# A selective-scan decoder: the input products of three of sixteen states made on GpSimd in SBUF and copied to PSUM by ScalarE

## The diff under test

For the states 1, 4 and 12 of each stage the B row is spread in the bank CC, in turn with the C rows, and ScalarE copies it to a tile BS in SBUF. GpSimd multiplies delta*u by it into a ring of two tiles DBS, which lie where two of the six decay tiles were, and ScalarE copies each group's product to DBU once the group's scan of the state before is done. VectorE makes no products for these states; the B row of the next state that it does make them for is spread one state earlier. The product of state 1 is made in the stage before, ahead of GpSimd's last product with C there.

```diff
@@ -47,8 +47,22 @@
 BCROWS = 2 * NST
 
 
-DA_RING, H_RING, G_RING, CS_RING, EXP_AHEAD = 6, 4, 8, 4, 3
+DA_RING, H_RING, G_RING, CS_RING, EXP_AHEAD = 4, 4, 8, 4, 3
 YSUM_LAG = 2
+
+
+POOL_B = (1, 4, 12)
+VEC_B = [n for n in range(NST) if n not in POOL_B]
+NPB, NVB, DBS_RING = len(POOL_B), len(VEC_B), 2
+B_ROW_AT = {1: -2, 4: 1, 12: 9}
+DBS_AT = {1: -1, 4: 2, 12: 10}
+
+
+def rows_at(n):
+    return [("c", n + 1)] * (0 <= n + 1 < NST) + [("b", m) for m in POOL_B if B_ROW_AT[m] == n]
+
+
+ROWS = [r for n in range(-2, NST - 1) for r in rows_at(n)]
 ARENA = 19968
 
 RT_SHIFT, RT_STEPS = 3, 12
@@ -177,6 +191,10 @@
         wout1 = sb("wout1", [P, P + 1])
         wqkvo = sb("wqkvo", [P, 4 * P])
 
+        BS = sb("BS", [P, HALF])
+        DBS = [ffw_flat[:, (DA_RING * CH + CS_RING + k * CH) * HALF:(DA_RING * CH + CS_RING + (k + 1) * CH) * HALF].rearrange("p (c t) -> p c t", c=CH)
+               for k in range(DBS_RING)]
+
         ident = const[:, C_ID:C_ID + P]
         mean_w = const[:, C_MEAN:C_MEAN + P]
         centre_w = const[:, C_CENTRE:C_CENTRE + P]
@@ -269,6 +287,7 @@
         wconv_ready = sem("wconv_ready")
         b_ready, c_ready, cs_ready, da_ready = sem("b_ready"), sem("c_ready"), sem("cs_ready"), sem("da_ready")
         dbu_ready, scan_done, g_ready, ysum_done = sem("dbu_ready"), sem("scan_done"), sem("g_ready"), sem("ysum_done")
+        dbs_ready = sem("dbs_ready")
         pe_out, vec_fin = sem("pe_out"), sem("vec_fin")
         gt_tok, gt_masked, gt_sum, gt_evac = sem("gt_tok"), sem("gt_masked"), sem("gt_sum"), sem("gt_evac")
         ln_xc, ln_sq, ln_var, ln_log, ln_rstd, ln_out = (sem(f"ln_{x}") for x in ("xc", "sq", "var", "log", "rstd", "out"))
@@ -283,6 +302,21 @@
 
         def T(s, n):
             return s * NST + n
+
+        def VB_(s, n):
+            return s * NVB + VEC_B.index(n)
+
+        def PB_(s, n):
+            return s * NPB + POOL_B.index(n)
+
+        def ROW(s, kind, n):
+            return s * len(ROWS) + ROWS.index((kind, n))
+
+        def placed_vec(j):
+            return 2 * T(j // NVB, VEC_B[j % NVB]) + 2 if j >= 0 else 0
+
+        def placed_pool(j):
+            return 2 * T(j // NPB, POOL_B[j % NPB]) + 2 if j >= 0 else 0
 
         def wait(eng, s, v):
             if v <= 0:
@@ -402,14 +436,29 @@
 
             def spread_b(s, n, h):
 
-                wait(pe, dbu_ready, 2 * T(s, n))
+                wait(pe, dbu_ready, placed_vec(VB_(s, n) - 1))
                 if n == 0:
                     pe.wait_ge(vec_prep, vec_step(s, "bc_lo"))
                 mm(BB, bc_sel[:, n * P:(n + 1) * P], parts[h][:], start=True, stop=True).then_inc(b_ready, 1)
 
-            def spread_c(s, n, h):
-                wait(pe, cs_ready, T(s, n))
-                mm(CC, bc_sel[:, (NST + n) * P:(NST + n + 1) * P], parts[h][:], start=True, stop=True).then_inc(c_ready, 1)
+            def spread_row(s, kind, n, h):
+                wait(pe, cs_ready, ROW(s, kind, n))
+                k = NST + n if kind == "c" else n
+                mm(CC, bc_sel[:, k * P:(k + 1) * P], parts[h][:], start=True, stop=True).then_inc(c_ready, 1)
+
+            def spread(s, n, h, nxt):
+
+                if n < 0:
+                    spread_b(s, 0, h)
+                elif n in VEC_B and n != VEC_B[-1]:
+                    spread_b(s, VEC_B[VEC_B.index(n) + 1], h)
+                elif n == NST - 1 and nxt is not None:
+                    spread_b(s + 1, 0, 1 - h)
+                for kind, m in rows_at(n):
+                    spread_row(s, kind, m, h)
+                if nxt is not None:
+                    for kind, m in rows_at(n - NST):
+                        spread_row(s + 1, kind, m, 1 - h)
 
             def skip(s, h, layer):
 
@@ -463,15 +512,11 @@
 
                 o = 1 - h
                 if lead:
-                    spread_b(s, 0, h)
-                    spread_c(s, 0, h)
+                    for kind, m in rows_at(-2):
+                        spread_row(s, kind, m, h)
+                    spread(s, -1, h, None)
                 for n in range(NST):
-                    if n + 1 < NST:
-                        spread_b(s, n + 1, h)
-                        spread_c(s, n + 1, h)
-                    elif nxt is not None:
-                        spread_b(s + 1, 0, o)
-                        spread_c(s + 1, 0, o)
+                    spread(s, n, h, nxt)
                     if fin and n < YSUM_LAG:
                         ysum(s - 1, NST - YSUM_LAG + n)
                     if n == PE_AT["skip"]:
@@ -809,10 +854,21 @@
                     last = A(o, d, ACT.Exp, scale=negA[h][:, c * NST + n:c * NST + n + 1])
                 last.then_inc(da_ready, 1)
 
-            def copy_c(s, n):
-                act.wait_ge(c_ready, T(s, n) + 1)
-                wait(act, g_ready, T(s, n) - CS_RING + 1)
-                A(CS[n % CS_RING], CC, ACT.Identity).then_inc(cs_ready, 1)
+            def copy_row(s, kind, n):
+                act.wait_ge(c_ready, ROW(s, kind, n) + 1)
+                if kind == "c":
+                    wait(act, g_ready, T(s, n) - CS_RING + 1)
+                    A(CS[n % CS_RING], CC, ACT.Identity).then_inc(cs_ready, 1)
+                else:
+                    wait(act, dbs_ready, PB_(s, n))
+                    A(BS[:], CC, ACT.Identity).then_inc(cs_ready, 1)
+
+            def place_products(s, n):
+
+                act.wait_ge(dbs_ready, PB_(s, n) + 1)
+                for c in range(CH):
+                    act.wait_ge(scan_done, 2 * T(s, n) - 1 + c)
+                    A(DBU[:, c], DBS[PB_(s, n) % DBS_RING][:, c], ACT.Identity).then_inc(dbu_ready, 1)
 
             def gate_copies(e):
                 for par in range(2):
@@ -838,12 +894,14 @@
                 if lead:
                     for n in range(EXP_AHEAD):
                         decay(s, n, h)
-                    copy_c(s, 0)
+                    for kind, m in rows_at(-2) + rows_at(-1):
+                        copy_row(s, kind, m)
                 for n in range(NST):
-                    if n + 1 < NST:
-                        copy_c(s, n + 1)
-                    elif nxt is not None:
-                        copy_c(s + 1, 0)
+                    for kind, m in rows_at(n):
+                        copy_row(s, kind, m)
+                    if nxt is not None:
+                        for kind, m in rows_at(n - NST):
+                            copy_row(s + 1, kind, m)
                     if kv and n == K_ACT:
                         for c in range(2):
                             act.wait_ge(at_proj, c + 1)
@@ -882,6 +940,8 @@
                             softplus(s + 1, o)
                     if n + EXP_AHEAD < NST:
                         decay(s, n + EXP_AHEAD, h)
+                    if n + 1 in POOL_B:
+                        place_products(s, n + 1)
                     if n + 1 == NST and nxt is not None:
                         for m in range(EXP_AHEAD):
                             decay(s + 1, m, o)
@@ -1049,7 +1109,7 @@
 
             def mul_b(s, n, h):
 
-                vec.wait_ge(b_ready, T(s, n) + 1)
+                vec.wait_ge(b_ready, VB_(s, n) + 1)
                 if n == 0:
                     vec.wait_ge(vec_prep, vec_step(s, "du1"))
                 for c in range(CH):
@@ -1086,7 +1146,8 @@
             def scan(s, h, nxt=None, fin=False, gates=False, kv=False):
                 o = 1 - h
                 for n in range(NST):
-                    mul_b(s, n, h)
+                    if n in VEC_B:
+                        mul_b(s, n, h)
                     if fin and n == VEC_AT["gated"]:
                         gated(s - 1, o)
                     if fin and n == VEC_AT["resid"]:
@@ -1338,12 +1399,27 @@
 
             def mul_c(s, n):
                 pool.wait_ge(scan_done, 2 * T(s, n) + 2)
-                pool.wait_ge(cs_ready, T(s, n) + 1)
+                pool.wait_ge(cs_ready, ROW(s, "c", n) + 1)
                 wait(pool, ysum_done, T(s, n) - G_RING + 1)
                 G_.tensor_tensor(G[n % G_RING], H[n % H_RING], CS[n % CS_RING].unsqueeze(1).broadcast_to([P, CH, HALF]), ALU.mult).then_inc(g_ready, 1)
 
-            def scan(s, conv_layer=None, kv=False):
-                for n in range(NST):
+            def mul_b(s, n):
+
+                j = PB_(s, n)
+                pool.wait_ge(cs_ready, ROW(s, "b", n) + 1)
+                pool.wait_ge(vec_prep, vec_step(s, "du1"))
+                wait(pool, dbu_ready, placed_pool(j - DBS_RING))
+                G_.tensor_tensor(DBS[j % DBS_RING], DU[s % 2], BS[:].unsqueeze(1).broadcast_to([P, CH, HALF]), ALU.mult).then_inc(dbs_ready, 1)
+
+            def scan(s, lead=False, last=False, conv_layer=None, kv=False):
+                for n in range(-1 if lead else 0, NST):
+                    for m in POOL_B:
+                        if DBS_AT[m] == n:
+                            mul_b(s, m)
+                        if DBS_AT[m] == n - NST and not last:
+                            mul_b(s + 1, m)
```

(10 more changed lines are left out.)

## The computation

```python
deltaA = jnp.exp(delta[..., None] * A)              # A: (256, 16 states)
dBu = delta[..., None] * B[:, :, None, :] * u[..., None]

def step(s, inp):
    dA_t, dBu_t, C_t = inp
    s = dA_t * s + dBu_t
    y = jnp.einsum('bdn,bn->bd', s, C_t)
    return (s, y)
...
y = y + xc * D_param
y = y * jax.nn.silu(z)
```

## Where the time went without the edit

| | us | share |
|---|---|---|
| median of three runs | 1114.8 (1109.93 to 1117.86) | |
| profiled execution, own time | 1109.56 | |
| its span | 1107.8 | |
| TensorE busy | 946.9 | 85% |
| VectorE busy | 750.0 | 68% |
| ScalarE busy | 597.3 | 54% |
| GpSimd busy | 396.0 | 36% |

### Its profile

One profiled execution on the slowest core, in us unless ns is written; L12 is line 12 of the kernel. 1 busy time (PEld: TensorE's weight loads), 2 busy tenths in 40 slices (PEclk: granted clock), 3 DMA queues, 4 the chain that ended last, 5 costly groups with the idle time before them and its releaser, 6 DMA issues.

```text
span 1107.8 us, 8435 instructions
## 1 busy us (share of the span) xinstructions
PE 946.9 (85%) x2648; PEld 398.8 (36%) x2648; DVE 750.0 (68%) x922; ACT 597.3 (54%) x954; POOL 396.0 (36%) x175
## 2 busy tenths in 40 slices
PE   6697678998999868788897978889898878899997
PEld 2233223444443323333332323333333334644443
DVE  0899955435221279999999999998999884442222
ACT  3776341013444557667585767757576553434444
POOL 1456442000000036575657566575556560000000
PEclk9799879999999989999999999999899899989999
DMA  6001000400000000100000000100000021000000
GB/s 222 0 1 37 1 1 11 160 9 1 0 1 1 0 0 1 37 10 0 10 11 36 1 0 10 38 10 0 10 1 1 0 103 50 1 1 0 1 1 20
DMA packets 5565, 22.11 MB, mean 20 GB/s; under 512 B 1136, under 2 KB 1264, under 8 KB 4656
## 3 DMA queue, kind: packets, MB, share of 16 engines
q1 hardware_dynamic: 5520, 21.57, 5.4%
HBM read 21.05 MB, written 0.52 MB: 19 GB/s over the span
## 4 chain that ended last, share of the span: by engine, by line
PE 51%; DVE 24%; issue 12%; ACT 12%; POOL 0%; DMA 0%; SPq 0%; DVEq 0%; ACTq 0%
DVE arena L1064 11%; PE bank L605 10%; PE bank L629 9%; DVE bank L1057 7%; PE bank L381 6%; PE bank L425 6%; PE bank L570 3%; PE bank L565 2%; ACT ffw L815 2%; PE bank L408 2%; PE bank L692 1%; ACT ffw L809 1%; PE bank L412 1%; PE bank L387 1%; ACT L793 1%
## 5 line engine op out<-in xcount | busy, mean ns | idle before, releaser
L1064 DVE TENSOR_TENSOR_SCAN arena<-ffw,bank 128x512 f32<-128x512 f32 x320 | 371.8, 1203 | 1.1 <-ACT ffw L809 0.5
L1343 POOL TENSOR_TENSOR arena<-arena,ffw 128x1024 f32<-128x1024 f32 x80 | 188.5, 2357 | 154.3 <-DVE arena L1064 117.6
L1343 POOL TENSOR_TENSOR KE_mid<-arena,ffw 128x1024 f32<-128x1024 f32 x80 | 188.6, 2358 | 142.1 <-DVE arena L1064 132.6
L1057 DVE TENSOR_TENSOR bank<-arena,bank 128x512 f32<-128x512 f32 x320 | 203.4, 681 | 21.6 <-PE bank L408 21.2
L815 ACT ACTIVATE ffw<-bank 128x512 f32<-128x512 f32 x160 | 95.0, 594 | 216.1 <-PE bank L412 215.9
L809 ACT ACTIVATE ffw<-arena,negA 128x504 f32<-128x504 f32 x320 | 208.2, 706 | 0.3
L425 PE MATMUL bank<-KE_mid,const 128*128 128x512 f32 x320 | 155.0, 613 | 4.2 <-POOL KE_mid L1343 4.2
L425 PE MATMUL bank<-arena,const 128*128 128x512 f32 x320 | 154.1, 613 | 0.0
L629 PE MATMUL bank<-arena,ffw 128*128 128x512 f32 x256 | 132.1, 598 | 3.7 <-ACT arena L942 3.6
L605 PE MATMUL bank<-X,ffw 128*128 128x512 f32 x256 | 133.2, 603 | 0.0
L408 PE MATMUL bank<-parts,bc_sel 96*128 96x512 bf16 x160 | 63.9, 399 | 76.8 <-DVE bank L1057 76.8
(11 more groups left out here) (153 smaller groups left out, 947.8 us busy)
## 6 DMA issues: line engine op xcount, KB each, us to landing
ffw<-in_w SPq DMA_DIRECT2D x4, 2048.0 KB, 11.7
wconv<-in_conv_w SPq DMA_DIRECT2D x5, 512.0 KB, 4.7
late<-in_late SPq DMA_DIRECT2D x10, 256.0 KB, 2.6
early<-in_early SPq DMA_DIRECT2D x5, 499.0 KB, 3.8
pio<-in_pin SPq DMA_DIRECT2D x1, 1024.0 KB, 11.6
pio<-in_pout SPq DMA_DIRECT2D x1, 1024.0 KB, 13.8
bc_sel<-in_bc_sel SPq DMA_DIRECT2D x1, 768.0 KB, 9.2
X<-in_x SPq DMA_DIRECT2D x1, 512.0 KB, 4.0
```

The lines of the kernel that those rows point to most:

```text
L1057: V.tensor_tensor(DBU[:, c], DU[h][:, c], BB, ALU.mult).then_inc(dbu_ready, 1)
L1064: V.tensor_tensor_scan(H[n % H_RING][:, c], DA[:, n % DA_RING, c], DBU[:, c], 0.0, ALU.mult, ALU.add).then_inc(scan_done, 1)
L1343: G_.tensor_tensor(G[n % G_RING], H[n % H_RING], CS[n % CS_RING].unsqueeze(1).broadcast_to([P, CH, HALF]), ALU.mult).then_inc(g_ready, 1)
```

## Forecast, written ahead of the run

VectorE's scans and products were taken to bound most of a stage, next-stage preparation its middle. Eight stages saving 1.3 us each (10) and two saving 3.3 (7) sum to 17 us: 1098 us, range 1080 to 1118.

## Measured

Change in run time: +8.7%.

The changed kernel takes 1211.1 us (median of four runs, 1203.58 to 1211.36) against 1113.2 us before: ratio 1.0866, interval 1.0813 to 1.0919. It is 98 us slower, where 1098 us had been forecast. The profiled execution is the fastest of them, 1203.58 us with a span of 1201.8.

A forecast was written before the change was run, and what follows sets the result against it.

The forecast's parts named there:

- TensorE and ScalarE bound the middle of a stage: Middle of a stage: preparing the next one, on TensorE and ScalarE and back to VectorE, also bounds it (606.0 to 629.5).
- the B row of state 12 is spread just where ScalarE comes out of its silu group: Step 9, bank of the C rows: TensorE must wait until ScalarE, just out of its silus, has copied C row 10.
- the term: Middle of a stage with a preparation: projection and split of B and C about 2 us later, state 12 gives 1.1 back.
- Time saved for states 1 and 4 lies ahead of it and should be kept: States 1 and 4, ahead of the bound middle of a stage: their saving, 2.2 us a stage, is kept.
- The stages without a preparation: Two stages that prepare no next one: each saves the full 3.3 us, 7 us together.
- the strongest way to the other side: Steps 1, 9, 14: hand-overs and ScalarE's ordered placements delay TensorE some 2 us each; about 1140 us; slower by over 1%: 0.15.
- lands while the other half is scanned: States without products: ScalarE's copy (about 0.60 us) is hidden behind a scan, so a state lasts about 2.31 us, not 3.42.
- The gain at best, 33 us: Scans of all ten stages: 1.1 us saved a state, 3.3 us a stage, 33 us at best.
- The window of 420 us: Profiled stretch, taken as seven stages of about 64 us: VectorE busy 395.8 us, idle 24.
- GpSimd's load and ScalarE's added busy time would not count by size: Every stage: GpSimd's three more products (45 us a stage) and ScalarE's added 5.4 us on 43 are off the path.

## Looking back

### Why the prediction was wrong

The main cause: the three extra B rows of a stage share the PSUM bank of the C rows, so each stands, in TensorE's program order, behind ScalarE's copy of the C row spread a moment before. With those rows and their copies left out, the changed kernel took 1133 us instead of 1211; with them put into the kernel before and used by nobody, it took 1174 instead of 1113; with the same rows spread and copied at the end of their steps (a step is an engine's work for one state), 1138. TensorE's waits for copies of C rows sum to 80.8 us in the changed kernel, against 4.0 before.

A second cause is the way that the products take instead. With the three rows left out, and the products still made on GpSimd and copied into PSUM by ScalarE, the kernel took 1133 us; with these products and copies gone too it took 1088. So this way costs some 45 us, more than the 23 us (1112 to 1088) that leaving VectorE's own products out gives.

Point by point:

- That TensorE and ScalarE bound the middle of a stage, and that the B row of state 12 is spread just where ScalarE comes out of its silu group, was right: a wait of 3.37 us is there in every stage with a preparation. Its size was off: from the scan of state 10 to that of state 13 a middle stage took 6.2 us more, where 2 us lost and 1.1 gained were forecast. The prediction let the projection and the split come 2 us later; the split came 5.0 us later (13.59 us after the silu group's table load instead of 8.63). Two things were left out of the term: another table load and two decays (1.28 and 1.32 us) lie between the silus and the copy in ScalarE's order, and the granted clock falls from 1.00 to 0.54 behind the wait, which makes the projection take 3.41 us instead of 1.88.
- The step "Time saved for states 1 and 4 lies ahead of it and should be kept" failed by as much. From state 15 to state 4 of the next stage 3.3 us were lost, where 2.2 us saved were forecast. The rows for states 1 and 4 have the same hand-over, with waits of 2.44 and 2.34 us a stage, and each has some 3 us at 0.53 clock behind it. No term of the sum priced them; but the next B row and the last sums of the stage before stand behind the wait.
- The stages without a preparation were to save 3.3 us each, as if row 12 cost nothing there. The last stage's scans took 71.8 us instead of 61.8, and from the first to the last scan of stage 1 it took 83.5 us instead of 81.6. At step 9 of the last stage TensorE waits 1.34 us for the copy of the C row and then runs at 0.51 of the clock for 6.9 us; the scans of states 11 and 12 start 3.2 and 6.0 us later against that of state 10 than before.
- The reverse had been put down as the strongest way to the other side, some 2 us at each of three hand-overs, 1140 us in all, with a chance of 0.15 for slower. The mechanism was named rightly and sized at a quarter: 25 us, and 98 measured. TensorE's own work, unchanged in count, grew by 42.8 us at the lower clock, and no term held that.
- That ScalarE's copy of one half "lands while the other half is scanned" was an assumption, and fails for states 1 and 12. The placements stand behind the decays of three states later, and at the head of a stage also behind that stage's first six decays (3.74 us); in most stages scans waited for them 2.37 us at state 1 and 1.24 us at state 12. With the rows moved, putting the placements ahead of the decays took the kernel from 1138 to 1118 us, and the wait at state 1 from 1.59 to 0.38 us.
- The gain at best, 33 us, was 23 measured: with the products of the three states left out and nothing in their place the kernel took 1088 us for 1112. The 3.3 us a stage were nearly right (3.2 in the middle stages, and the last scan ended 29 us sooner); 7.7 us were lost again in two stretches outside the scans, between stages 1 and 2 (225.6 us for 222.1) and behind the last one (208.8 for 204.6); why is open.
- The window of 420 us holds six and a half stages, not the seven that the prediction names; the sum goes by the length of a stage and does not change.
- That GpSimd's load and ScalarE's added busy time would not count by size was half right. VectorE waits for GpSimd once in the changed kernel, 3.6 us, as it does at one place before (2.8 us), and ScalarE's placements wait 1.0 us in all, for scans. What failed is that the place of ScalarE's work in its order counts, not its sum.

The granted clock was 0.63 over the 3.37 us wait, 0.54 behind it, and 1.00 again while the engine kept working. The Trainium skill ("TensorE: Matmul & The Clock Gate", Part 1) states that the throttled state is the default and activity releases it. The trace agrees on the release.

With both orders mended the kernel is at 1118 us, 7 us over the kernel before and 30 us over the one without these products. But six middle stages take 63.0 us each there, no more than the 63.4 before. The profiled executions differ by 8.4 us, and 6.3 of them lie in the two stretches outside the scans (224.2 us for 222.1, 208.8 for 204.6), where the granted clock is 0.971 and 0.934 for 0.992 and 0.965. Whether the mended order causes that is open.

Open too is what makes up the 30 us: TensorE waits 19.7 us there for copies of B rows and VectorE 17.1 us for placements, 4.8 of it once; what each is worth was not tried. Nor was a kernel in which TensorE's clock is held up through the waits, so what share of the loss is the clock's and what the waits' is not shown.

### What to carry to other kernels

Before a second user is given a buffer that passes between two in-order engines, look up what the consumer does between the two uses, in its own program order; the producer can have to wait that whole time, and with it everything behind it in its order. A busy share, here ScalarE's 54%, tells nothing on it. Price the way back of the moved work too: here it cost more than the work that it replaced. Put such a hand-over at the end of the producer's step, and work that the bottleneck waits for ahead of work that is needed three steps later: these two changes of order were worth 73 and 20 us here, and the work was the same.

### What the runs showed of the hardware

Three waits of TensorE in one stage, of 2.34 to 3.37 us, were each followed by 3.2 to 3.8 us at 0.53 to 0.54 of the full clock, although the engine was then busy without a pause. The clock did not always fall within the wait: over two of them it was still 1.00. Nor did it take so long a wait: in the last stage 1.34 us of waiting was followed by 6.9 us at 0.51, with TensorE busy for 6.8 of them. For the projection the low clock is 1.5 us more (3.41 for 1.88), on top of the 3.37 us waited. Over the kernel TensorE was busy for 42.8 us more with the same matmuls, at a mean clock of 0.916 instead of 0.961.
